# Layer 3's self-attention: who puts the split keys and queries together

**Trace summary.** How to read it: one execution, slowest core, us unless ns; L and a number is a source line. 1 busy time by engine, 2 the same in 40 slices (tenths; PEclk the granted TensorE clock), 3 DMA queues, 4 the chain that set the end, 5 groups by cost and what they waited for, 6 DMA issues and landing times. The chain is left out here.

```text
span 4358.9 us, 72369 instructions
## 1 busy us (share of the span) xinstructions
PE 4044.0 (93%) x26524; PEld 2864.6 (66%) x26524; DVE 2754.8 (63%) x6263; ACT 2779.4 (64%) x4848; POOL 857.5 (20%) x755
## 2 busy tenths in 40 slices
PE   7897999999899999999999999789999999988799
PEld 6654444454477777777777777547888888864467
DVE  7655888887565665556565565465555555548656
ACT  6523667777267666666767666437777777757456
POOL 2100000000000000000000000006777777751200
PEclk9898899999899999999999999899999999989899
DMA  2100433230100000000000000100000000000100
GB/s 73 39 1 29 80 49 47 48 43 10 44 12 13 1 12 1 12 1 13 1 13 12 1 1 1 43 16 9 9 8 9 8 1 1 1 9 1 39 4 8
DMA packets 55897, 78.90 MB, mean 18 GB/s; under 512 B 10164, under 2 KB 47172, under 8 KB 54444
## 3 DMA queue, kind: packets, MB, share of 16 engines
q1 hardware_dynamic: 51084, 67.97, 7.3%
q10 hardware_dynamic: 4464, 6.30, 0.4%
HBM read 51.31 MB, written 4.19 MB: 13 GB/s over the span
## 5 line engine op out<-in xcount | busy, mean ns | idle before, releaser
L2405 POOL TENSOR_TENSOR L3a_p_lo<-L3a_wq,L3a_p_hi 128x512 fp32r<-128x512 f32 (+1 forms) x480 | 623.4, 1310 | 262.9 <-ACT L3a_p_hi L2355 254.5
L1255 DVE CUSTOM_DVE_ANT_0 L2a_sc<-L2a_score,L2a_mask_n 128x804 f32<-128x804 f32 x512 | 498.8, 991 | 212.8 <-issue 199.5
L1145 ACT ACTIVATE L2a_pt<-L2a_ring 128x512 f32<-128x512 f32 x768 | 431.2, 598 | 167.9 <-PE L2a_ring L1034 164.2
L603 ACT ACTIVATE L1a_work<-L1a_ring 128x1024 f32<-128x1024 f32 x416 | 412.4, 1026 | 161.5 <-PE L1a_ring L435 161.4
L717 DVE TENSOR_REDUCE L1a_mx<-L1a_ring 128x2 f32<-128x1024 f32 x384 | 456.3, 1221 | 50.7 <-PE L1a_ring L454 46.2
L1034 PE MATMUL L2a_ring<-L2a_ident,L2a_sc 128*128 128x128 f32 x3072 | 437.2, 280 | 13.2 <-ACT L2a_pt L1145 8.4
L1130 ACT ACTIVATE L2a_sc<-L2a_sc,L2a_nb 128x1608 f32<-128x1608 f32 x256 | 417.1, 1631 | 0.7 <-DVE L2a_nb L1260 0.7
L2493 DVE TENSOR_REDUCE L3a_mx<-L3a_ring 128x1 f32<-128x402 f32 (+2 forms) x640 | 316.2, 537 | 145.3 <-PE L3a_ring L2207 137.6
L1034 PEld LDWEIGHTS L2a_ring<-L2a_ident,L2a_sc 128*128 128x128 f32 x3072 | 339.1, 142 | 90.2 <-issue 40.8
L2354 ACT ACTIVATE L3a_wq<-L3a_ring 128x512 f32<-128x512 f32 (+1 forms) x480 | 283.8, 591 | 159.9 <-PE L3a_ring L2129 102.8
L1049 PE MATMUL L2a_res<-L2a_pt,L2a_v 128*64 128x256 f32 (+1 forms) x3328 | 375.4, 382 | 1.6 <-ACT L2a_pt L1145 1.6
(11 more groups left out here) (742 smaller groups left out, 8742.8 us busy)
## 6 DMA issues: line engine op xcount, KB each, us to landing
L1a_keys<-L1a_k_hi SPq DMA_DIRECT2D x224, 52.0 KB
L1a_kt<-in_ctx_t SPq DMA_DIRECT2D x8, 800.5 KB, 4.4
L2a_ct<-in_ctx_t SPq DMA_DIRECT2D x8, 800.5 KB, 4.3
L1a_keys<-L1a_k_lo SPq DMA_DIRECT2D x112, 52.0 KB
L0a_cx<-in_ctx SPq DMA_DIRECT2D x16, 320.0 KB, 3.8
L3a_cx<-in_ctx SPq DMA_DIRECT2D x16, 320.0 KB, 3.6
L2a_mask_u<-in_mask SPq DMA_DIRECT2D x16, 200.1 KB, 4.4
L1a_scr_q<-L1a_keys SPq DMA_DIRECT2D x3, 1024.0 KB
```

The source lines that it names most:

```text
L603: act.activation(probs[:, (par * NU + u) % c.PS, :, :], ring[tile][:, :, :], ACT.Exp).then_inc(tile_free[tile], 1)
L1145: ins = act.activation(pt[:, t:t + 4, g // 3, q], bank[:, :].rearrange("p (t q) -> p t q", t=4), ACT.Copy)
L1255: dve.tensor_tensor_reduce(sc[:, two, e, w].rearrange("p (k j) -> p k j", k=2), score[e][:, :, 0:CH], mask_n[:, r % 2, w].rearrange("p (k ...
L2405: pool.tensor_tensor(p_lo[0:r, at % PL, 0:W], probs[0:r, at % 2, 0:W], p_hi[0:r, at % PH, 0:W].bitcast(F32), ALU.subtract).then_inc(part_o ...
```

**Starting point.**

- median of 3 runs: 4359.4 us
- the profiled execution: 4360.64 us
- its span: 4358.9 us
- TensorE busy over the span: 4044.0 us (93%)
- VectorE busy: 2754.8 us (63%)
- ScalarE busy: 2779.4 us (64%)
- GpSimd busy: 857.5 us (20%)
- 3904 to 3936 us of the trace: TensorE, VectorE, ScalarE, GpSimd busy: 20.65, 24.23, 19.45, 2.92 us
- 4066 to 4116 us: the same: 41.32, 31.99, 24.93, 6.93 us

**Computes.**

```python
def _msa(x, w_qkv, w_proj):            # D = 128, H = 16 heads, DK = 8
    qkv = (x @ w_qkv).reshape(b, n, 3, H, DK)
    q = qkv[:, :, 0].transpose(0, 2, 1, 3)
    k = qkv[:, :, 1].transpose(0, 2, 1, 3)
    v = qkv[:, :, 2].transpose(0, 2, 1, 3)
    attn = jnp.einsum('bhnd,bhmd->bhnm', q, k) * (1.0 / np.sqrt(DK))
    attn = jax.nn.softmax(attn, axis=-1)
    y = jnp.einsum('bhnm,bhmd->bhnd', attn, v)
    return y.transpose(0, 2, 1, 3).reshape(b, n, d) @ w_proj
x = x + _msa(_layernorm(x, ln1_w, ln1_b), w_qkv, w_proj)
```

**Patch.** ScalarE writes the upper part with its sign and mask already in it (a scale by row), and the query's upper part twice, once for each `e`. Putting together is then a plain addition of two tiles. For block 0 VectorE does it, for blocks 1 to 3 GpSimd, at the same places of the common order. The semaphores that told VectorE of the upper parts alone are gone; the one of the freed PSUM bank remains.

```diff
-        q_hi, q_x = sb("q_hi", [P, 2, 512], F32R), sb("q_x", [P, 2, 2, 512])
+        q_hi, q_x = sb("q_hi", [P, 2, 2, 512], F32R), sb("q_x", [P, 2, 2, 512])
...
-                act.activation(k_hi[:, k % 2, :], bank[:, :], ACT.Identity, bias=cols[:, 6:7], scale=1.0).then_inc(k_ok, 1)
+                act.activation(k_hi[:, k % 2, :], bank[:, :], ACT.Identity, bias=cols[:, 6:7], scale=cols[:, 0:1])
                 free(act.activation(k_x[:, k % 2, :], bank[:, :], ACT.Copy, scale=cols[:, 1:2]), "key", at)
...
-                act.activation(q_hi[:, k % 2, :], bank[:, :], ACT.Copy).then_inc(q_ok, 1)
+                for e in range(2):
+                    act.activation(q_hi[:, k % 2, e, :], bank[:, :], ACT.Copy, scale=cols[:, 2 + 2 * e:3 + 2 * e])
                 act.activation(q_x[:, k % 2, 0, :], bank[:, :], ACT.Copy, scale=cols[:, 3:4])
                 free(act.activation(q_x[:, k % 2, 1, :], bank[:, :], ACT.Copy, scale=cols[:, 5:6]), "query", at)
...
+            def key_lo(at):                                    # GpSimd
+                n, g = at
+                k = n * NG + g
+                if n:
+                    aux_taken(pool, "key", at)
+                    pool.tensor_tensor(keys[:, g, span(n)], k_hi[:, k % 2, :].bitcast(F32), k_x[:, k % 2, :],
+                                       ALU.add).then_inc(keys_ok, 1)
+
+            def query_lo(at):
+                n, g = at
+                k = n * NG + g
+                if n:
+                    aux_taken(pool, "query", at)
+                    for e in range(2):
+                        ins = pool.tensor_tensor(queries[:, g, e, span(n)], q_hi[:, k % 2, e, :].bitcast(F32), q_x[:, k % 2, e, :],
+                                                 ALU.add)
+                    ins.then_inc(queries_ok, 1)
...
-                dve.wait_ge(k_ok, k + 1)                       # VectorE
-                aux_taken(dve, "key", at)
-                dve.scalar_tensor_tensor(keys[:, g, span(n)], k_hi[:, k % 2, :].bitcast(F32), cols[:, 0:1], k_x[:, k % 2, :], ALU.mult,
-                                         ALU.add).then_inc(keys_ok, 1)
+                if n == 0:
+                    aux_taken(dve, "key", at)
+                    dve.tensor_tensor(keys[:, g, span(n)], k_hi[:, k % 2, :].bitcast(F32), k_x[:, k % 2, :],
+                                      ALU.add).then_inc(keys_ok, 1)
...
-                dve.wait_ge(q_ok, k + 1)
-                aux_taken(dve, "query", at)
-                for e in range(2):
-                    ins = dve.scalar_tensor_tensor(queries[:, g, e, span(n)], q_hi[:, k % 2, :].bitcast(F32),
-                                                   cols[:, 2 + 2 * e:3 + 2 * e], q_x[:, k % 2, e, :], ALU.mult, ALU.add)
-                ins.then_inc(queries_ok, 1)
+                if n == 0:
+                    aux_taken(dve, "query", at)
+                    for e in range(2):
+                        ins = dve.tensor_tensor(queries[:, g, e, span(n)], q_hi[:, k % 2, e, :].bitcast(F32), q_x[:, k % 2, e, :],
+                                                ALU.add)
+                    ins.then_inc(queries_ok, 1)
```

More of the change, by code:

```diff
@@ L1447, in build_self @@
         ring_free = [sem(f"ring_free{k}") for k in range(2)]
-        k_ok, q_ok, keys_ok, queries_ok, parts_ok = [sem(n) for n in ("k_ok", "q_ok", "keys_ok", "queries_ok", "parts_ok")]
+        keys_ok, queries_ok, parts_ok = [sem(n) for n in ("keys_ok", "queries_ok", "parts_ok")]
         pv_ok, oraw_ok, on_ok, xo_ok = [sem(n) for n in ("pv_ok", "oraw_ok", "on_ok", "xo_ok")]
@@ L1734, in denominator @@
                                    ALU.mult).then_inc(wide_ok, 1)
-            run(dict(scale=scale_of, resid=resid, denominator=denominator))
+            def key_lo(at):
[14 more added lines that the diff above has]
+                    ins.then_inc(queries_ok, 1)
+            run(dict(scale=scale_of, resid=resid, denominator=denominator, key_lo=key_lo, query_lo=query_lo))
         @block.vector
```

**Effect.** The kernel needs nearly the same time, 0.3% less.

The changed kernel took 4348.74 us (median of 10 runs, 4344.33 to 4352.9) beside 4361.35 us of the kernel before (10 runs, 4357.27 to 4366.93): 12.6 us less, ratio 0.997 with the 95% interval 0.996 to 0.9979. In a later comparison it took 4348.2 us (5 runs, 4343.6 to 4349.95) beside 4371.01 us (15 runs, 4358.65 to 4374.03): 22.8 us less, ratio 0.9952, interval 0.9939 to 0.9964.

What follows compares the result with a forecast made beforehand. TensorE and VectorE were taken to share the limit beside the attention, TensorE alone after the change. 12 us of waiting back, less 2.5 us lost in block 0, gave net 9 to 10 us saved: 4350 us, range 4343 to 4358.

Steps and rivals of the forecast that it cites:

- some 12 of 16.6 us of waiting come back: Blocks 1 to 3, 3936 to 4066 us: of TensorE's 16.6 us idle ahead of the maxima's scores, 12 were expected back.
- the sum: Whole kernel: 12 us of TensorE's waiting back, 2.5 us lost in block 0, net 9 to 10 us saved, 4350 us.
- VectorE's busy time falls and TensorE becomes the limit: 3936 to 4066 us: VectorE falls from 110.7 to about 81 us busy, leaving TensorE, busy 111.6 us, as the limit.
- GpSimd has room: 3936 to 4066 us: 33 additions at 1.31 us add 43 us, 68 of 130 busy, half a unit or more slack.
- VectorE's key additions no longer meet GpSimd's widening: Blocks 1 to 3: collisions go, where one key add took 2.04 us instead of about 0.75 beside GpSimd's 1.91 us widening.
- ScalarE pays about 9 us for its writes: 3936 to 4066 us: an extra, scaled query write, 0.7 to 0.8 us each, takes ScalarE from 91.2 to about 100 us.
- block 0 loses 2.5 us: Before 3936 us: four queries cost ScalarE 0.7 us more each with nothing to hide behind, 2.5 us lost.
- both terms: The 12 us of TensorE's waiting expected back in blocks 1 to 3, and the 2.5 us loss expected in block 0.
- The way to the other side: Query units and block changes: longer ScalarE turns and late GpSimd query parts hold TensorE as long as VectorE did; 4362 us.

**Why the prediction was right.**

The main cause: VectorE's turn held TensorE, and the additions of keys and queries were what made that turn long. A unit, below, is one batch with one group of heads, 32 in all, cut by an instruction that comes once in each. In seven units in the middle (17 to 23), at the whole clock and with equal matmuls, TensorE's idle time ahead of the scores for the maxima fell from 6.9 to 0.8 us and the units from 41.81 to 36.73 us; over units 9 to 23 the idle time fell from 14.1 to 1.8 us and the units from 92.1 to 80.6 us, 11.5 us less (11.1 in a second pair of profiles). With the new writes kept and all additions put back on VectorE, the wait was 6.4 us again, those units took 41.35 us, and the kernel took 4365.85 us beside 4371.01 us of before and 4348.2 us of the changed kernel.

Point by point:

- That some 12 of 16.6 us of waiting come back was the core of the sum. It was read from 3936 to 4066 us of the kernel before; in 3936 to 4060 us of the changed kernel, with one unit more of work, 4.3 us are left. Right in size. Of what is left 1.6 us still end with VectorE's reduction, and 1.9 us are the wait of the next point.
- That VectorE's busy time falls and TensorE becomes the limit: over units 9 to 23 VectorE's went from 79.1 to 62.7 us, and TensorE is busy 77.1 of 80.6 us. Right.
- That GpSimd has room, with half a unit or more of slack before the tiles are read: 33 additions at 1.31 us were put down as 43 us, and they took 1.27 to 1.28 us each. The room is there, but the slack failed once. In unit 6 the scores for the maxima of unit 9, taken ahead, the first that read that query, start 0.10 us after GpSimd's pair of query additions ends, and TensorE has waited 1.93 us (1.91 in the second profile). The trace gives no releaser, but by the kernel's order these matmuls wait for that pair and for a score buffer, and the reduction that frees the buffer had ended at 3962.34 us. GpSimd was held by the small steps of the next block's normalization until 3962.4 us:

```profile
3962.55 2.49 POOL L1751 TENSOR_TENSOR L3s_queries<-L3s_q_hi,L3s_q_x 128x512 fp32r<-128x512 f32 x2
3965.14 0.50 PE L1546 MATMUL L3s_ring<-L3s_keys,L3s_queries 64*128 64x256 f32 x4 [1.93 <-issue]
```

- That VectorE's key additions no longer meet GpSimd's widening: right. In unit 13, where the clock held, the kernel before took 7.6 us with such a meeting and the changed one 5.7. With the keys alone on GpSimd the kernel took 4353.92 us, with the queries alone 4365.34 us, beside 4371.01 us. The Trainium skill (GPSIMD Engine Reference, 1. Specifications) says that GpSimd's way into SBUF is shared with VectorE, and that VectorE's instructions with two SBUF inputs contend. The trace agrees: an addition of two SBUF tiles takes 2.04 instead of 0.68 to 0.75 us beside the widening, while the addition with one input in PSUM stays at 0.66 us beside it.
- That ScalarE pays about 9 us for its writes: it does. Each query has two scaled writes of 0.686 us in place of one of 0.598, and the key's upper part, which the prediction took as unchanged, went from 0.687 to 0.779 us. In the middle only 0.4 us of TensorE's waiting in seven units falls to it. The Trainium skill (ScalarE: Activation LUTs, What ACT_TABLE_LOAD costs) puts about 93 ns on each operand that is a column in SBUF in place of an immediate; the two differences here, 88 and 92 ns, agree.
- That block 0 loses 2.5 us: mis-sized, and its edge misplaced. The writes themselves cost 1.4 to 2.3 us up to block 0's last query additions; the first result then came 3.2 us later in one pair of profiles and at the same time in the other, with the clock at another level there in each. With block 0 written in the old way the kernel took 4347.39 us, not measurably less. The loss doesn't end there: in units 6 and 7, which have a key and a query each, ScalarE was the limit before already (the scores waited 1.66 us for the exponential at 3967 us), and they went from 13.8 to 14.8 us together. With the new writes kept and VectorE adding everything they took 14.8 us too, which fits the writes as the cause.
- What the sum left out is the clock. In the kernel before its mean was 0.95 in the middle, in the changed one 0.99, and the last seven units, with the same work, took 32.0 to 38.2 us by the clock alone. In the first pair of profiles units 1 to 24 got 17.8 us shorter, with what the clock gave among it, where the sum had 12; block 0 (3.2), the last seven units (1.2) and the expert stage behind (1.1) took 5.5 us back, where it had 2.5. So both terms were too small, and that their difference came near, 9 to 10 us forecast and 12.6 measured, is in part luck; in the second comparison it was 22.8 us.

The way to the other side, ScalarE and GpSimd holding TensorE as long as VectorE did, came only in small parts: in units 17 to 23 TensorE waited 0.4 us for ScalarE, and once, in unit 6, 1.9 us for GpSimd's queries.

**What to carry to other kernels.**

When one engine's reduction ends each wait of TensorE, whatever else stands in that engine's order ahead of it is on the path, until another engine is the limit: here 8.4 us less of VectorE's time made seven units 5.1 us shorter, and then TensorE was the limit. Work that only has to be done a unit later belongs on an engine with slack, even at twice the time per instruction. Check the slack where that engine has other work in its order: here it failed at the one place where GpSimd's normalization steps came first. Compare equal work, by the start of an instruction that comes once in each unit, before comparing windows of equal time, and take the clock's stretches apart: units 9 to 23 gave 11 us twice, the whole gave 12.6 and 22.8 us. Look for the meeting of two engines that comes right ahead of a long wait of TensorE: beside the changed kernel it cost 1.9 us where the clock held and 4.7 us where the clock fell behind it.

**What the runs showed of the hardware.**

- Not only VectorE's long additions are held up beside GpSimd, tiny instructions are too. Beside a GpSimd addition, VectorE's 128x4 writes of the negated maxima, of about 0.175 us, took up to 1.26 us (in the kernel with all additions on VectorE none of them took over 0.27 us). Timeline of the changed kernel:

```profile
3962.55 2.49 POOL L1751 TENSOR_TENSOR L3s_queries<-L3s_q_hi,L3s_q_x 128x512 fp32r<-128x512 f32 x2
3962.75 1.17 DVE L1816 SCALAR_TENSOR_TENSOR L3s_parts<-L3s_top,L3s_parts 128x4 bf16<-128x4 f32 x2
```

  A pair that takes 0.25 us otherwise took 1.17 us. Among the 90 such instructions between 3936 and 4060 us five pairs were longer than 0.4 us, all beside GpSimd's query additions, some 3.6 us more of VectorE's time together. This price was not in the sum.
- A wait of TensorE of 2.46 us for a late reduction was followed at once by a clock of 0.50 for over 5 us, and the unit took 10.44 instead of 5.7 us. In the same kernel a wait of the same 2.46 us, at 4008 to 4011 us, was followed by a clock of 1.00, and with all additions on VectorE the clock was low before the late reduction: what decides it stays open.
- Why the median of the kernel before is 4361 us in the first comparison and 4371 us in the two later ones, which ran on two chips, is settled only as far as the place: in one profile of each, 10.3 of 12.3 us lie in the attention, most of it in units at a clock below 1.00. What sets the moments of the falls in the last units was not tested.
